# The expert stage of layer 1 also normalises and transposes its output and splits the weights for the dense attention of layer 2

## The diff under test

The separate pass l2i is gone. The expert stage now normalises each batch's output while the next batch runs: statistics after chunk 3, apply after chunk 4, transposes on TensorE after chunk 5, copy on ScalarE, store to DRAM; the last batch's norm follows the last sum. The statistics of the next batch's input move from after chunk 4 to after chunk 3. The attention's weights are loaded in the expert stage into the buffer that held the raw gate and up weights, and GpSimd scales and splits them there in five steps, in batches 1 to 4 and 6; the split weights lie in a buffer that both stages share. The attention stage no longer loads or splits them.

```diff
@@ -148,87 +148,6 @@
-def attention_inputs_stage(nc, A, name, h_in, xT_d):
-
-    with ExitStack() as ctx:
-        st = Stage(nc, ctx, name)
-        x = st.sb("x", [P, 2, TB, D])
...
-                dve.sem_inc(s_xfree, 2)
-                with dve.Fori(0, B // 2) as i:
-                    for u in range(2):
-                        b = i * 2 + u
-                        c = Chain(dve, s_dve)
-                        dve.wait_ge(s_x[u], (i + 1) * 16)
-                        norm_stats(dve, c, x[:, u], stats, mv, 1e-5, veps[:]).then_inc(s_var, 1)
-                        dve.wait_ge(s_rstd, b + 1)
-                        dve.wait_ge(s_t, b)
-                        norm_apply(dve, c, y[:, u], x[:, u], mv, rstd)
-                        c.wait()
-                        dve.sem_inc(s_xfree, 1)
...
-                pe.wait_ge(s_ident, 1)
-                with pe.Fori(0, B // 2) as i:
-                    for u in range(2):
-                        b = i * 2 + u
-                        pe.wait_ge(s_y, b + 1)
-                        pe.wait_ge(s_xT, b * 2)
-                        for k, n in enumerate((P, D - P)):
-                            for t in range(TB):
-                                m = pe.transpose(ps_t[0:n, u, k, t * P:(t + 1) * P], y[:, u, t, k * P:k * P + n],
-                                                 ident[:])
...
-                        for k, n in enumerate((P, D - P)):
-                            act.activation(xT[0:n, u, k], ps_t[0:n, u, k], ACT.Copy).then_inc(s_xT, 1)
-                        act.wait_ge(s_xT, b * 2 + 2)
-                        for k, n in enumerate((P, D - P)):
-                            act.dma_start(xT_d[b, k * P:k * P + n], xT[0:n, u, k]).then_inc(s_out[u], 16)
...
@@ -873,7 +792,7 @@
-def dense_attention_stage(nc, A, name, xT_d, w_d, qkv_bias, proj_w, proj_b, h_in, h_out):
+def dense_attention_stage(nc, A, name, xT_d, Wm, proj_w, proj_b, h_in, h_out):
-        Wm = st.sb("Wm", [P, 4, 3 * INNER], F32R)
-        W = prob[:].rearrange("p a h t s -> p (a h t s)")[:, 0:3 * 3 * INNER].rearrange("p (k n) -> p k n", k=3)
-                sp.dma_start(W[:, 0], w_d[0:P]).then_inc(s_w, 16)
-                sp.dma_start(W[0:TAIL, 1], w_d[P:D]).then_inc(s_w, 16)
-                sp.dma_start(W[TAIL:P, 1], w_d[P:D]).then_inc(s_w, 16)
-                sp.dma_start(W[64:65, 2], qkv_bias.unsqueeze(0)).then_inc(s_w, 16)
-                sp.dma_start(W[96:97, 2], qkv_bias.unsqueeze(0)).then_inc(s_w, 16)
-                pe.wait_ge(s_wh, 8)
-                pe.wait_ge(s_wl, 6)
-                c.link(dve.memset(Wm[TAIL:P, 3].bitcast(F32), 0.0))
-                dve.wait_ge(s_w, 80)
-                parts = ((slice(0, INNER), DH ** -0.5), (slice(INNER, 3 * INNER), 1.0))
-                for part, factor in parts:
-                    for rows, to, k in ((slice(0, P), 0, 0), (slice(0, P), 2, 1), (slice(64, 65), 3, 2), (slice(96, 97), 3, 2)):
-                        dve.tensor_scalar(Wm[rows, to, part], W[rows, k, part], factor, None, ALU.mult).then_inc(s_wh, 1)
-                for i, (part, factor) in enumerate(parts):
-                    dve.wait_ge(s_wh, 4 * (i + 1))
-                    for rows, to, hi, k in ((slice(0, P), 1, 0, 0), (slice(0, TAIL), 3, 2, 1), (slice(96, 97), 3, 3, 2)):
-                        dve.scalar_tensor_tensor(Wm[rows, to, part], W[rows, k, part], factor,
-                                                 Wm[rows, hi, part].bitcast(F32), ALU.mult, ALU.subtract).then_inc(s_wl, 1)
@@ -2597,7 +2495,7 @@
                 second_norm(B - 1)
 
 
-def stage_l1_ffn(nc, A, h_in, h_out):
+def expert_mixture_stage(nc, A, h_in, h_out, xT_d, Wm):
 
 
 
@@ -2606,6 +2504,8 @@
     N = E * C
     R = 3
     HALF = D - P
+    QKV, QS = 3 * 768, 768
+    Q_SCALE = 64 ** -0.5
     with ExitStack() as ctx:
         st = Stage(nc, ctx, "l1f")
         x = st.sb("x", [P, 2, TB, D])
@@ -2613,7 +2513,9 @@
         xT = st.sb("xT", [P, 2, KC, S])
         xh = st.sb("xh", [P, 2, KC, S], F32R)
         xl = st.sb("xl", [P, 2, KC, S], F32R)
-        Wg, Wu = st.sb("Wg", [P, KC, E, I]), st.sb("Wu", [P, KC, E, I])
+        raw = st.sb("raw", [P, 2 * KC * E * I])
+        Wg, Wu = (raw[:, k * KC * E * I:(k + 1) * KC * E * I].rearrange("p (k e i) -> p k e i", k=KC, e=E) for k in range(2))
+        W2 = raw[:, 0:2 * QKV].rearrange("p (k n) -> p k n", k=2)
         gate, up = ([st.sb(f"{n}{part}", [P, KC, E, I], F32R) for part in ("hi", "lo")] for n in ("gate", "up"))
         Wd = st.sb("Wd", [P, E, C, D])
         Wr = st.sb("Wr", [P, KC, R])
@@ -2629,6 +2531,9 @@
         ident = st.sb("ident", [P, P])
         stats, mv = st.sb("stats", [P, TB, 6]), st.sb("mv", [P, TB, 2])
         veps, rstd, mhalf = st.sb("veps", [P, TB]), st.sb("rstd", [P, TB]), st.sb("mhalf", [P, TB])
+        y2, xT2 = st.sb("y2", [P, TB, D]), st.sb("xT2", [P, KC, S])
+        stats2, mv2 = st.sb("stats2", [P, TB, 6]), st.sb("mv2", [P, TB, 2])
+        veps2, rstd2 = st.sb("veps2", [P, TB]), st.sb("rstd2", [P, TB])
         ps_t = st.ps("ps_t", [P, KC, S])
         ps_g, ps_u = st.ps("ps_g", [P, 2, S]), st.ps("ps_u", [P, 2, S])
         ps_d = st.ps("ps_d", [P, TB, 256])
@@ -2639,6 +2544,8 @@
         names = "var rstd y t tc xs r rl p pw g u sg h d acc dve pool ident zero zd".split()
         (s_var, s_rstd, s_y, s_t, s_tc, s_xs, s_r, s_rl, s_p, s_pw, s_g, s_u, s_sg, s_h, s_d, s_acc,
          s_dve, s_pool, s_ident, s_zero, s_zd) = (st.sem(n) for n in names)
+        s_var2, s_rstd2, s_y2, s_t2, s_c2, s_x2, s_w2, s_b2, s_wm = (
+            st.sem(n) for n in ("var2", "rstd2", "y2", "t2", "c2", "x2", "w2", "b2", "wm"))
         hi, ho = batch_tiles(h_in), batch_tiles(h_out)
         with nc.Block() as block:
 
@@ -2667,11 +2574,24 @@
                 load(1)
                 sp.dma_start(Wd[:, 0], A["L1_ffn_shared_down"]).then_inc(s_wd, 16)
                 sp.dma_start(Wd[:, 1:], A["L1_ffn_routed_down"]).then_inc(s_wd, 16)
+                sp.wait_ge(s_gs, 2)
+                sp.wait_ge(s_us, 2)
+                for rows, k, src in ((slice(0, P), 0, slice(0, P)), (slice(0, HALF), 1, slice(P, D)),
+                                     (slice(HALF, P), 1, slice(P, D))):
+                    sp.dma_start(W2[rows, k], A["L2_attn_qkv_w"][src]).then_inc(s_w2, 16)
                 for b in range(B):
                     sp.wait_ge(s_acc, E * (b + 1))
                     sp.dma_start(ho[b], o[:, b % 2]).then_inc(s_out[b % 2], 16)
                     if b + 2 < B:
                         load(b + 2)
+                    sp.wait_ge(s_c2, b + 1)
+                    sp.dma_start(xT_d[b, 0:P], xT2[:, 0]).then_inc(s_x2, 16)
+                    sp.dma_start(xT_d[b, P:D], xT2[0:HALF, 1]).then_inc(s_x2, 16)
+                    if b == 3:
+                        sp.wait_ge(s_wm, 3)
+                        for row in (64, 96):
+                            sp.dma_start(W2[row:row + 1, 0], A["L2_attn_qkv_b"].unsqueeze(0)).then_inc(s_b2, 16)
+                sp.wait_ge(s_x2, B * 32)
                 for u in range(2):
                     sp.wait_ge(s_out[u], B // 2 * 16)
 
@@ -2700,11 +2620,50 @@
                 make_identity(pool, c, ident[:]).then_inc(s_ident, 1)
                 c.link(pool.memset(mhalf[:], -0.5))
                 pool.memset(zeros[:], 0.0).then_inc(s_zero, 1)
+                def next_root(b):
+                    pool.wait_ge(s_var2, b + 1)
+                    pool.tensor_tensor(rstd2[:], veps2[:], mhalf[:], ALU.pow).then_inc(s_rstd2, 1)
+
+                def next_weights(step):
+
+
+                    if step == 0:
+                        pool.wait_ge(s_w2, 48)
+                        c.link(pool.tensor_scalar(W2[:, :, 0:QS], W2[:, :, 0:QS], Q_SCALE, None, ALU.mult))
+                        pool.tensor_copy(Wm[:, 0], W2[:, 0]).then_inc(s_wm, 1)
+                    elif step == 1:
+                        pool.wait_ge(s_wm, 1)
+                        pool.tensor_tensor(Wm[:, 1], W2[:, 0], Wm[:, 0].bitcast(F32), ALU.subtract).then_inc(s_wm, 1)
+                    elif step == 2:
+                        c.link(pool.memset(Wm[HALF:P, 3].bitcast(F32), 0.0))
+                        pool.tensor_copy(Wm[:, 2], W2[:, 1]).then_inc(s_wm, 1)
+                    elif step == 3:
+                        pool.wait_ge(s_wm, 3)
+                        pool.tensor_tensor(Wm[0:HALF, 3], W2[0:HALF, 1], Wm[0:HALF, 2].bitcast(F32),
+                                           ALU.subtract).then_inc(s_wm, 1)
+                    else:
+                        pool.wait_ge(s_b2, 32)
+                        pool.wait_ge(s_wm, 4)
+                        for row in (64, 96):
+                            bias, to = W2[row:row + 1, 0], Wm[row:row + 1, 3]
+                            c.link(pool.tensor_scalar(bias[:, 0:QS], bias[:, 0:QS], Q_SCALE, None, ALU.mult))
+                            c.link(pool.tensor_copy(to, bias))
```

(129 more changed lines are left out.)

## What the kernel has to compute

```python
h = h + _L1_ffn_ref(_layernorm(h), shared_gate, shared_up, shared_down,
                    routed_gate, routed_up, routed_down, router_w, routing_bias)
h = h + _L2_attn_ref(_layernorm(h), qkv_w, qkv_b, proj_w, proj_b)

def _L1_ffn_ref(x, ...):                    # 1 shared and 3 routed experts, I = 384
    shared_out = (silu(x @ shared_gate) * (x @ shared_up)) @ shared_down
    probs = sigmoid(x @ router_w + routing_bias)
    scores, indices = top_k(probs, 2)
    scores = scores / scores.sum(-1)
    g = einsum('bsh,ehi->ebsi', x, routed_gate)
    u = einsum('bsh,ehi->ebsi', x, routed_up)
    out_e = einsum('ebsi,eih->ebsh', silu(g) * u, routed_down)
    return shared_out + einsum('ebsh,bse->bsh', out_e, combine_w)

def _L2_attn_ref(x, qkv_w, qkv_b, proj_w, proj_b):   # 12 heads of 64
    q, k, v = split(einsum('bnd,od->bno', x, qkv_w) + qkv_b)
    attn = softmax(q @ k.T / sqrt(64))
    return (attn @ v) @ proj_w.T + proj_b
```

## Baseline

| | |
|---|---|
| time, median of 3 runs | 4324.05 us (4320.13 to 4347.84) |
| the profiled execution | 4346.4 us, span 4344.6 us |
| mean granted TensorE clock | 0.833 of full speed |
| TensorE matmul, VectorE, ScalarE, GpSimd busy | 77%, 57%, 41%, 45% |
| expert stage: first transpose, last sum begins | 1949.7 us, 2355.57 us |
| pass l2i: first instruction, last copy begins | 2360.71 us, 2403.62 us |
| attention stage: first transfer issued, last memset that the split of the first batch waits for, first product | 2408.59 us, 2413.03 + 0.91 us, 2441.26 us |
| attention stage: split of the first batch on GpSimd | 2422.40 to 2429.54 us; its second operation 1.34 us |
| expert stage: idle of VectorE ahead of the norm's statistics, ended by the load of x | 11.7 us in 7 batches |
| granted clock in the expert stage | 0.96 in each stretch from 1985 to 2300 us, 1.00 from 2300 to 2345 us |

### Profiler output for the unedited kernel

How to read it: one execution, slowest core, us unless ns; L and a number is a source line. 1 busy time by engine, 2 the same in 40 slices (tenths; PEclk the granted TensorE clock), 3 DMA queues, 4 the chain that set the end, 5 groups by cost and what they waited for, 6 DMA issues and landing times. The chain is left out here.

```text
span 4344.6 us, 55204 instructions
## 1 busy us (share of the span) xinstructions
PE 3352.8 (77%) x18066; PEld 2491.2 (57%) x18066; DVE 2459.3 (57%) x5565; ACT 1782.4 (41%) x3621; POOL 1962.5 (45%) x2865
## 2 busy tenths in 40 slices
PE   4520798888883569978997499999977765976894
PEld 3420454444541568867886255555546655976794
DVE  5777467777777664434343566666653285336221
ACT  3688257777787522211121133333322221431221
POOL 6546367777776224311010355555532154555223
PEclk8555799999996788758998699999987865985897
DMA  4200100000000420010301200000014301851443
GB/s 103 55 22 19 29 19 19 19 19 19 19 16 15 149 64 15 16 43 23 117 23 45 66 10 13 17 18 13 8 32 146 105 26 56 232 161 46 145 139 95
DMA packets 297896, 238.71 MB, mean 55 GB/s; under 512 B 135048, under 2 KB 260764, under 8 KB 297052
## 3 DMA queue, kind: packets, MB, share of 16 engines
q1 hardware_dynamic: 245410, 180.95, 15.2%
q10 hardware_dynamic: 41456, 32.25, 2.5%
q0 software_dynamic: 10752, 22.03, 1.8%
HBM read 159.97 MB, written 74.76 MB: 54 GB/s over the span
## 5 line engine op out<-in xcount | busy, mean ns | idle before, releaser
L678 ACT ACTIVATE l0a_junk<-l0a_ax,l0a_mid 128x768 bf16<-128x768 f32 x424 | 392.9, 928 | 147.4 <-POOLq L415 125.1
L1247 ACT ACTIVATE l2a_prob<-l2a_ps_s 128x512 f32<-128x512 f32 x384 | 208.6, 596 | 408.6 <-PE l2a_ps_s L1134 408.6
L794 DVE TENSOR_SCALAR_CACHE_REDUCE l0a_junk<-l0a_ax,l0a_mid 128x768 bf16<-128x768 f32 x344 | 335.3, 1008 | 60.9 <-POOLq L415 57.5
L1026 POOL TENSOR_TENSOR l2a_total<-l2a_total,l2a_prob 128x512 f32<-128x512 f32 x192 | 240.8, 1279 | 144.6 <-ACT l2a_prob L1247 144.5
L1295 DVE TENSOR_REDUCE l2a_nmax<-l2a_ps_m 128x1 fp32r<-128x512 f32 x384 | 243.6, 676 | 88.3 <-PE l2a_ps_m L1113 87.2
L761 DVE TENSOR_REDUCE l0a_nmax<-l0a_ps_m 128x2 fp32r<-128x1024 f32 x192 | 234.5, 1221 | 77.4 <-PE l0a_ps_m L534 75.7
L566 PE MATMUL l0a_ps_o<-l0a_prob,l0a_v 128*64 128x512 f32 x768 | 219.3, 651 | 41.9 <-ACT l0a_outT L666 41.9
L389 POOL TENSOR_TENSOR l0a_total<-l0a_total,l0a_prob 128x1024 f32<-128x1024 f32 x96 | 227.7, 2372 | 15.5 <-ACT l0a_prob L659 14.9
L659 ACT ACTIVATE l0a_prob<-l0a_ps_s 128x1024 f32<-128x1024 f32 x192 | 194.1, 1011 | 86.7 <-PE l0a_ps_s L555 86.6
L1026 POOL TENSOR_TENSOR l2a_total<-l2a_prob 128x512 f32<-128x512 f32 x96 | 120.9, 1280 | 227.1 <-ACT l2a_prob L1247 227.1
L1146 PE MATMUL l2a_ps_o<-l2a_prob,l2a_v 128*64 128x512 f32 x768 | 207.2, 619 | 1.3 <-DVE l2a_att L1311 1.0
(11 more groups left out here) (722 smaller groups left out, 9705.1 us busy)
## 6 DMA issues: line engine op xcount, KB each, us to landing
l3m_w<-in_L_attn_W_dram SPq DMA_DIRECT2D x24, 576.0 KB, 4.1
d_l0a_att<-l0a_o SPq DMA_DIRECT2D x8, 1536.0 KB, 5.7
l0o_a<-d_l0a_att SPq DMA_DIRECT2D x7, 1536.0 KB, 7.6
l3m_w<-in_L_attn_W_dram SPq DMA_DIRECT2D x24, 384.0 KB, 4.5
l3m_w<-in_L_attn_W_dram SPq DMA_DIRECT2D x48, 192.0 KB, 5.2
l4m_w<-in_L_ffn_wo_dram SPq DMA_DIRECT2D x16, 576.0 KB, 3.8
l0a_shift<-l0a_nmax SPq DMA_DIRECT2D x384, 0.5 KB, 2.0
d_l_xs<-l1f_zeros ACTq DMA_DIRECT2D x1, 6144.0 KB, 21.2
```

Of the source, the lines that this page charges most:

```text
L678: return act.activation(junk[:, t], ax[:, b % 2, t, :], ACT.Sign, bias=mid[:, b % 2, t:t + 1], scale=-1.0, accum_out=cnt[:, b % 2, t:t + 1])
L794: return dve.tensor_scalar(junk[:, t], ax[:, b % 2, t, :], mid[:, b % 2, t:t + 1], None, ALU.is_ge, ALU.add, accum_out=cnt[:, b % 2, t:t + 1])
L1026: pool.tensor_tensor(to, pr[:, 0, :] if k == 1 else to, pr[:, k, :], ALU.add).then_inc(s_sum, 1)
L1247: act.activation(prob[:, j % 2, head, t, :], ps_s[:, head], ACT.Exp).then_inc(s_p, 1)
```

## Expected

The prediction took TensorE to bound the expert stage and summed 4324 - 40 - 22 + 8 + 7 = 4277 us, said as 4278, with a range of 4257 to 4304 us.

## Timing with the edit

Run time went down by 1.3%.

The changed kernel takes 4272.96 us in the median of 4 runs (4270.54 to 4288.03), against 4326.17 us for the kernel before in 4 runs. The ratio is 0.987, with a 95% interval of 0.9842 to 0.9899: 44 to 68 us less, 56 us in the middle. The profiled execution took 4274.51 us, its span is 4272.7 us, the mean granted clock 0.845 (before: 0.833, in an execution of 4346.4 us, 20 us above that kernel's median).

A forecast was written before the change was run, and what follows sets the result against it.

The forecast's parts named there:

- The pass between the stages taken away: Between last expert sum and attention stage: its start moves from 2408.6 to about 2368.5 us, 40 us saved.
- The weight split off the attention stage: Attention stage's start to first product: memsets and first batch's split remain, 10.5 instead of 32.7 us, 22 us saved.
- The transposes: Expert stage: eight more in each of seven batches, paid in full on TensorE at about 0.14 us each, 8 us.
- The stalls: Expert stage: two norms ahead of a gate product TensorE needs; about 1 us a batch, 7 us given back.
- The feared way to the slow side: Expert stage: VectorE stalls TensorE, 40 us; clock falls from 0.96 to 0.9, 22 us; about 4340 us; slower given 0.04.

The follow-up runs named there:

- the second pair: The changed kernel and the kernel before, each run once more without edit on another chip for a second trace: 4284.04 us and 4322.82 us.

## Review

### Why the prediction was right, and where its terms were off

The change makes the kernel about 53 us shorter by the medians (4326.17 to 4272.96 us). The main cause is that the way from the last expert sum to the attention's first product shrank from 84.7 to 21.7 us, by 63 us, in two traces of each kernel alike (85.0 and 21.7 in the second pair); the expert stage gave back about 10 us (406.9 and 405.5 before, 417.4 and 414.6 after). 63 less 10 is 53; the 95% interval of the ratio allows 44 to 68 us. The prediction, 4278 us with 4257 to 4304, had the sum as -40 - 22 + 8 + 7 = -47.

- **The pass between the stages taken away, 40 us: right.** It was to leave one norm, a store and a barrier behind the last sum. From the sum's end to the next stage's start it is now 11.2 us, forecast 11.5, before 51.6. With the norm part alone in place, the way to the first product was 40.2 us shorter.
- **The weight split off the attention stage, 22 us: right in size, with a misread row and an unspoken condition.** The first product comes 10.15 us after the attention stage's start, forecast 10.5, before 32.7. The estimate of 5 us for the first batch's split on GpSimd came out at 4.5 us, against 7.1 beside VectorE's work on the weights. The estimate took a cast of 0.70 us for one with VectorE idle; VectorE was scaling weights beside it, so that the price was close is in part luck (the cast takes 0.61 us when VectorE is idle). And the sum let the split start with the end of the memsets, which needs the first batch's transfer to have landed: before, the cast waited for it until 13.8 us after the start. With the weights' transfers gone from in front of it, it landed in time. With the weight part alone in place, the way was 22.5 us shorter and the expert stage no longer than before (407.0 us). That the split hides on GpSimd held there; in the changed kernel its last operation, of 5.1 us, held up VectorE and through it TensorE, for 1.1 us.
- **The transposes, 8 us: right in the work, not in what the stage grew by.** 56 transposes take 6.7 us of weight loads in the stage, less than forecast, as half of them are 64 wide. The work is paid: the accounts below need it in full. But the stage does not grow by it when the clock moves at the same time: the kernel before with 56 transposes more had a stage of 405.1 us, not 407 + 7.
- **The stalls, about 1 us a batch, 7 us: right in size and in the main cause.** TensorE waits 7.6 us (6.8 in the second trace) where it waited 1.7, so 5.9 more (5.1). The cause of 6.5 us of them is the load of the next input: VectorE stands for it ahead of the second norm's apply. With the statistics moved behind that apply the wait ahead of the second norm's transposes vanished and the stage was 409.8 us. The other 1.1 us are those behind GpSimd's last weight operation, which the prediction did not have.
- **The step that was missing: the granted clock.** The prediction took the clock as it was, and as a danger if gaps came. Before, TensorE was busy without a gap and the clock still dropped from 2.4 to 1.2 GHz for 3.4 us right behind the routing of every next batch: seven drops, 11.9 us of work (in the second trace six and 9.9, five of them behind a routing). In the changed kernel there are three, 6.3 us (4.8 in the second trace), and in both traces only one of them is behind a routing; the other two are at waits of 3.5 and 2.3 us. Those 5 us more clock make up for most of the transposes. The feared way to the slow side, 40 us of stalls and a lower clock through more gaps, did not come: the stalls were 7.6 us, and with more gaps the stage's clock was higher. (The 4340 us given for it count the 7 us of stalls twice; with 40 us in their place it is 4332.)

The sum came close in part by luck: it had 15 us given back where 10.5 and 9.1 were measured, and the two misses of the stage, a clock that gained 5 us and a start that lost 1.4 and 1.8 us, were in no term of it.

The account of the stage, from the first traces: 6.7 for transposes + 5.9 for stalls (7.6 - 1.7) - 5.6 for the clock (11.9 - 6.3) + 1.4 at the start (first transpose to first gate product 16.15 us, before 14.71) is 8.4, where 10.5 was measured. About 2 us are not put down to anything. From the second traces it is 6.7 + 5.1 - 5.1 + 1.8 = 8.5, where 9.1 was measured; for the kernel with the statistics moved 6.6 - 0.4 - 3.4 = 2.8, measured 2.9; for the kernel before with more transposes 6.6 - 0.4 - 8.5 = -2.3, measured -1.8; with the norm alone 6.7 + 3.2 - 1.8 = 8.1, measured 9.5. The 1.4 and 1.8 us at the start are a wait for the small load of the routing bias, which landed 7.7 and 7.9 us after its issue in the two traces of the changed kernel. With the norm alone and with the statistics moved it took 4.8 and 4.7 us, and nothing waited for it. Why it is late in two traces is not known.

TensorE: Matmul & The Clock Gate, a page of the Trainium skill, says in its section What's actually happening that the clock is set by how busy the array has been recently, in windows that run free of the kernel. The trace agrees in this much: the drops came at waits of TensorE and behind the routing, whose 16 products have 3 columns each, and the same routing went with a drop in one run and without it in another. What decides it for a given batch is not settled. Behind a routing it dropped seven and five times in the two traces of before, twice with 56 transposes added to that kernel, but five times with the norm alone in place, four with the statistics moved and once in each trace of the changed kernel, which all have 56 transposes more too.

Both parts of the change are needed for the 63 us and neither needs the other: 40.2 + 22.5 = 62.7.

### What to carry to other kernels

Price a pass between two barriers by what stays on the end when it is folded into its neighbour: here one batch's norm, a store and a barrier, 11.2 us of 51.6. When work is folded into an in-order engine's queue, put nothing that waits for a transfer ahead of work that another engine waits for; one moved call took the wait of 6.5 us away. Look beside each long GpSimd operation for short VectorE operations that last as long as it does: here one of 0.16 us took 5.05. And on a full TensorE look in stretches of a few us at where the granted clock drops: the drops cost 3.4 to 12.0 us in the eight traces of this stage, where the added work was 6.7 us, and a single trace does not tell what moved them.

### What the runs showed of the hardware

- The granted clock fell to half for 3.4 us although TensorE's busy row showed no gap (6.00 us busy of 6.00, clock 0.72), right behind 16 products of 3 columns. A second run of the same kernel had such a drop behind five of the seven routings instead of all seven.
- GpSimd's operations depend on what VectorE does beside them: the cast of 128x512 took 0.61 us with VectorE idle and 1.34 us beside its work on the weights (0.70 us in one case), the subtraction of 128x512 took 1.26 against 1.85 to 2.65 us.
- VectorE's depend on GpSimd's as well. An operation on 128x4 numbers with two inputs from SBUF, 0.16 us elsewhere, lasted 5.0 us beside GpSimd's 5.1 us subtraction and ended with it, in each of the four traces with the weight split on GpSimd and in none of the four without. VectorE's product of 128x512, with one of its inputs in PSUM, took its usual 0.69 us beside another such subtraction. SBUF — State Buffer, a page of the Trainium skill, has the two engines share one pair of ports that one instruction holds for all its length while the other engine's is blocked (SBUF: two separate sides); the operation held until GpSimd's ended agrees with that.
- The layer 1 attention stage, untouched, ended at 1898.7 and 1923.6 us in two runs of the same kernel; over the stretch from 1820 to 1880 us the granted clock was 0.91 in one and 0.69 in the other.
